# A state-space scan whose inputs are spread in bursts of four row groups and multiplied into SBUF

## The edit

The spreading of two pairs is one burst of four matmuls, one in each group of 32 rows, into the banks 0 to 3, issued once every two pairs. It waits until VectorE has made the products of the two pairs before. VectorE makes the two products of a burst one behind the other, from PSUM into `hid` in SBUF, with one drain behind both, and each scan then reads its product from `hid` and writes `hid` in place. So a product waits for the weighing that frees its `hid`, which the scan did before. The semaphores of `xd`, B and C become one, and `keep_busy` counts 4 units in every pair where it was 5 and 3 by turns (less the pair's other work).

```diff
-            def spread_u(k):
-
-                c, g, i, half = place(k)
+            def spread_two(q):
+
+                c, g, i, _ = place(2 * q)
                 pe.wait_ge(s_u, DG * c + g + 1)
-                if k >= 2:
-                    pe.wait_ge(s_scan, k - 1)
-                for x in range(2):
-                    r = slice(64 * half + 32 * x, 64 * half + 32 * x + 32)
-                    last = pe.matmul(ps[:, U_BANK[k % 2] + x, :], pick[r, K_U + i * P:K_U + (i + 1) * P], uT[c % 2][r, g, :],
+                if q:
+                    pe.wait_ge(s_prod, 2 * q)
+                for x in range(4):
+                    r = slice(32 * x, 32 * x + 32)
+                    last = pe.matmul(ps[:, x, :], pick[r, K_U + i * P:K_U + (i + 1) * P], uT[c % 2][r, g, :],
                                      start=True, stop=True)
                 last.then_inc(s_uf, 1)
...
-                units = 7 - 2 - (2 if n % 2 else 0) - sum(cost[job[0]] for job in todo)
+                units = 7 - 3 - sum(cost[job[0]] for job in todo)
...
-            for k in range(2):
-                spread_u(k)
+            spread_two(0)
             for k in range(NCH * PAIRS):
                 c, n = divmod(k, PAIRS)
-                if k + 2 < NCH * PAIRS:
-                    spread_u(k + 2)
+                if k % 2 == 0 and k + 2 < NCH * PAIRS:
+                    spread_two(k // 2 + 1)
...
-            def scan_pair(k):
+            def spread_inputs(k):
 
                 c, b = k // PAIRS, U_BANK[k % 2]
-                bx = ps[:, b:b + 2, :]
                 if k % PAIRS == 0:
-                    ve.wait_ge(s_bc, 2 * c + 1)
-                ve.wait_ge(s_uf, k + 1)
-                ve.tensor_tensor(bx, bx, Bt[c % 2].rearrange("p (a t) -> p a t", a=1).broadcast_to((P, 2, CN)), ALU.mult)
-                ve.drain()
-                ve.wait_ge(s_dec, 2 * k + 2)
+                    ve.wait_ge(s_low, 3 * c + 2)
+                if k % 2 == 0:
+                    ve.wait_ge(s_uf, k // 2 + 1)
                 if k >= 3:
                     ve.wait_ge(s_hc, k - 2)
-                ve.tensor_tensor_scan(hid[k % 3], dec[k % 3], bx.rearrange("p x t -> p (x t)"), 0.0, ALU.mult, ALU.add)\
+                ve.tensor_tensor(hid[k % 3].rearrange("p (x t) -> p x t", x=2), ps[:, b:b + 2, :],
+                                 Bt[c % 2].rearrange("p (a t) -> p a t", a=1).broadcast_to((P, 2, CN)), ALU.mult).then_inc(s_prod, 1)
+
+            def scan_pair(k):
+
+                if k % 2 == 0:
+                    spread_inputs(k)
+                    spread_inputs(k + 1)
+                    ve.drain()
+                ve.wait_ge(s_dec, 2 * k + 2)
+                ve.tensor_tensor_scan(hid[k % 3], dec[k % 3], hid[k % 3], 0.0, ALU.mult, ALU.add)\
                   .then_inc(s_scan, 1)
```

More of the change, by code:

```diff
@@ L215, in tower @@
         s_wfree = {b: sem(f"s_wfree{b}") for b in (4, 5, 7)}
-        s_hn, s_xT, s_sig, s_z, s_xd, s_bc = [sem(n) for n in ("s_hn", "s_xT", "s_sig", "s_z", "s_xd", "s_bc")]
+        s_hn, s_xT, s_sig, s_z, s_low, s_prod = [sem(n) for n in ("s_hn", "s_xT", "s_sig", "s_z", "s_low", "s_prod")]
         s_sp, s_dt, s_u = sem("s_sp"), sem("s_dt"), sem("s_u")
@@ L572, in weigh_hidden @@
                 if k % PAIRS == 0:
-                    pool.wait_ge(s_bc, 2 * c + 2)
+                    pool.wait_ge(s_low, 3 * c + 3)
                 pool.wait_ge(s_scan, k + 1)
@@ L741, in enter_low @@
                 act.activation(xd, ps[:, b, :], ACT.Copy).then_inc(s_wfree[b], 1)
-                act.drain().then_inc(s_xd, 1)
+                act.drain().then_inc(s_low, 1)
             def enter_steps(c, g):
@@ L762, in enter_bc @@
                 act.activation((Bt, Ct)[x][c % 2], ps[:, b, :], ACT.Copy).then_inc(s_wfree[b], 1)
-                act.drain().then_inc(s_bc, 1)
+                act.drain().then_inc(s_low, 1)
             def leave_scale(c):
@@ L1094, in enter_steps @@
             def enter_steps(c, g):
-                pe.wait_ge(s_xd, c + 1)
+                pe.wait_ge(s_low, 3 * c + 1)
                 b = seat("edt", c, g)
```

## What the kernel has to compute

```python
xdbl = jnp.einsum('bld,kd->blk', z, W_xproj)
dt_in, Bm, Cm = jnp.split(xdbl, [DT_RANK, DT_RANK + D_STATE], axis=-1)
dt = jax.nn.softplus(jnp.einsum('blr,dr->bld', dt_in, W_dt) + b_dt)
A_bar = jnp.exp(dt[..., None] * A)
Bx = (dt * z)[..., None] * Bm[:, :, None, :]
...
_, h = jax.lax.associative_scan(comb, (A_bar, Bx), axis=1)
y = jnp.einsum('blds,bls->bld', h, Cm) + D_skip * z
```

## Baseline

| what | before |
|---|---|
| median of 3 runs | 1625.37 us |
| profiled execution, its own time | 1638.02 us |
| its span | 1636.1 us |
| first scan starts, last scan starts | 100.9 us, 568.0 us |
| scans, mean of one | 96, 2287 ns |
| products with B, mean of one | 96, 1216 ns |
| weighings on GpSimd, mean of one | 96, 2352 ns |
| spreading, TensorE busy | 115.6 us |

### Its profile

How to read it: one execution, slowest core, us unless ns; L and a number is a source line. 1 busy time by engine, 2 the same in 40 slices (tenths; PEclk the granted TensorE clock), 3 DMA queues, 4 the chain that set the end, 5 groups by cost and what they waited for, 6 DMA issues and landing times.

```text
span 1636.1 us, 21680 instructions
## 1 busy us (share of the span) xinstructions
PE 1340.6 (82%) x6312; PEld 848.0 (52%) x6313; DVE 777.7 (48%) x1503; ACT 556.5 (34%) x943; POOL 536.2 (33%) x564
## 2 busy tenths in 40 slices
PE   0548799999899873699898487899999889999992
PEld 0223343353353463699798274574665745555551
DVE  1376589677687753111111644635446342333333
ACT  0355367766755310132222131513416011222220
POOL 5358789667675561011111000000000160112120
PEclk9969899899899885699999657788897889999996
DMA  6155165444443114799985200000000133545423
GB/s 134 19 135 129 46 176 129 121 110 109 124 123 94 40 59 122 220 281 267 251 256 172 77 1 1 1 0 0 0 1 0 75 113 117 175 138 161 152 79 128
DMA packets 69700, 177.33 MB, mean 108 GB/s; under 512 B 9952, under 2 KB 34272, under 8 KB 69440
## 3 DMA queue, kind: packets, MB, share of 16 engines
q1 hardware_dynamic: 41216, 137.01, 29.9%
q10 hardware_dynamic: 19584, 21.33, 5.0%
q0 software_dynamic: 8832, 18.17, 3.8%
HBM read 154.16 MB, written 22.31 MB: 108 GB/s over the span
## 4 chain that ended last, share of the span: by engine, by line
PE 59%; DVE 10%; issue 8%; POOL 7%; POOLq 5%; ACT 3%; DMA 3%; DVEq 2%; ACTq 1%; SPq 1%
PE ps L1043 33%; PE ps L1375 3%; PE ps L1475 3%; PE ps L1174 3%; PE ps L1357 3%; DVE arena L1797 3%; PE ps L1354 2%; PE ps L1355 2%; POOL ew_in L577 2%; PE ps L1188 2%; POOL ew_out L577 2%; PE ps L1365 1%; PE ps L1204 1%; DMA arena<-sorted 1%; PE ps L1467 1%
## 5 line engine op out<-in xcount | busy, mean ns | idle before, releaser
L1797 DVE TENSOR_TENSOR_SCAN arena<-arena,ps 128x1024 f32<-128x1024 f32 x96 | 219.5, 2287 | 39.0 <-ACT arena L834 14.6
L677 POOL DMA_INDIRECT token<-arena,ids_i x88 | 84.6, 961 | 425.2 <-DVEq L1956 213.1
L1043 PE MATMUL ps<-xTF,wreg 96*128 96x512 f32 x352 | 199.3, 712 | 8.2 <-DVE arena L2002 4.4
L1174 PE MATMUL ps<-arena,pick 32*128 32x512 f32 x384 | 115.6, 690 | 48.7 <-DVE arena L1797 36.8
L531 POOL TENSOR_SCALAR x_all<-row_f 128x4 f32<-128x4 f32 (+2 forms) x5 | 1.2, 243 | 435.4 <-DVEq L1717 435.4
L1043 PE MATMUL ps<-xT,wreg 96*128 96x512 f32 (+3 forms) x296 | 132.9, 597 | 7.5 <-DVEq L2017 5.4
L577 POOL TENSOR_TENSOR ew_in<-arena 128x1024 f32<-128x1024 f32 x48 | 112.6, 2352 | 68.6 <-PE ps L1188 41.2
L1792 DVE TENSOR_TENSOR ps<-ps,arena 128x1024 f32<-128x1024 f32 x96 | 116.7, 1216 | 38.2 <-PE ps L1174 36.9
L1043 PEld LDWEIGHTS ps<-xTF,wreg 96*128 96x128 f32 x352 | 73.9, 224 | 99.8 <-issue 88.7
L577 POOL TENSOR_TENSOR ew_out<-arena 128x1024 f32<-128x1024 f32 x48 | 112.5, 2352 | 28.8 <-PE ps L1188 15.0
L834 ACT ACTIVATE arena<-arena,wreg 128x508 f32<-128x508 f32 x128 | 84.5, 710 | 57.9 <-DVE arena L1797 32.1
(11 more groups left out here) (264 smaller groups left out, 2357.9 us busy)
## 6 DMA issues: line engine op xcount, KB each, us to landing
arena<-dt SPq DMA_DIRECT2D x64, 512.0 KB, 4.8
ew_in<-dt SPq DMA_DIRECT2D x32, 512.0 KB, 4.6
arena<-in_e_all SPq DMA_DIRECT2D x16, 896.0 KB, 5.4
ew_out<-in_e_out SPq DMA_DIRECT2D x20, 675.0 KB, 8.0
arena<-in_e_out SPq DMA_DIRECT2D x20, 675.0 KB, 8.0
arena<-in_e_low ACTq DMA_DIRECT2D x48, 256.0 KB, 2.6
ew_in<-in_e_in SPq DMA_DIRECT2D x20, 576.0 KB, 7.6
arena<-in_e_in SPq DMA_DIRECT2D x20, 576.0 KB, 7.3
```

What stands on the lines that cost most here:

```text
L677: pool.indirect_dma_start(token_rows[m], bass.IndirectOffsetOnAxis(ids_i[k][:, 0:1], 0), yb[k], None)\
L1043: last = pe.matmul(o, lhs, rhs, start=(n == 0), stop=(n == len(pairs) - 1))
L1174: last = pe.matmul(ps[:, U_BANK[k % 2] + x, :], pick[r, K_U + i * P:K_U + (i + 1) * P], uT[c % 2][r, g, :], start=True, stop=True)
L1797: ve.tensor_tensor_scan(hid[k % 3], dec[k % 3], bx.rearrange("p x t -> p (x t)"), 0.0, ALU.mult, ALU.add)\
```

## On the chip

Run time went up by 6.9%.

The changed kernel takes 1735.62 us (median of 4, 1732.21 to 1742.11) against 1626.51 us for the kernel before on the same chips (median of 4, 1618.12 to 1639.97). The ratio is 1.0695, with a 95% interval of 1.0654 to 1.0735: it is about 109 us slower. The profiled execution took 1742.11 us with a span of 1740.3 us, 104 us more than the span of the profiled execution before (1636.1 us).

What follows compares the result with a forecast made beforehand. The prediction took scans and GpSimd's SBUF-reading work as running one after the other: 557 us against 469, at least 88 more. With 20 us of hand-overs and 10 to 20 of waiting, about 120 us more gave 1745 us, range 1690 to 1795.

Steps and rivals of the forecast that it cites:

- The exclusion: Scan stage: a scan with both operands in SBUF and a GpSimd operation reading SBUF exclude each other for their whole length.
- The sum: Scan stage: at least 88 us from serial work, plus hand-overs and waiting stretches, about 120 us more in all.
- hand-overs between the engines: Scan stage: hand-overs at 48 bursts, estimated at 0.4 us each, add 20 us.
- stretches where both stand idle: At each chunk's turn: VectorE and GpSimd both wait for TensorE or ScalarE, estimated at 10 to 20 us.
- end-to-end term: Scan stage: scans and GpSimd's work must run one after the other, 557 us against 469 us, at least 88 us more.
- The shorter spreading: TensorE: half the bursts, each no longer than before, removes at most some 55 us of 115.6; hidden in the forecast time.
- its strongest way to a better time: Scan takes no part in the exclusion and half the saved spreading reaches the end: 1600 us; faster by over 1% 0.05.

## Looking back

### Why the prediction was right, and where its steps were off

The main cause of the loss is that the scan's second operand moved from PSUM to SBUF. A VectorE scan that reads two operands from SBUF and a GpSimd operation that reads SBUF then exclude each other: the mean scan went from 2287 to 2883 ns, the mean weighing (GpSimd's product of the states with C) from 2352 to about 2990 ns, and the stage of the scans from 469 to 574 us. Moving the products to SBUF and scanning there, with the spreading left by pairs, makes the kernel 122 us slower by itself (1752.87 against 1630.71 us). With the whole change made but the products kept in PSUM, the kernel takes 1659.43 us instead of 1735.62.

The Trainium skill states in "SBUF — State Buffer", section "Who interferes with whom", that a VectorE instruction with two SBUF inputs contends with a GpSimd instruction that reads SBUF, and not with one that only writes it. The trace agrees: the scan's mean was 2883 ns beside GpSimd's weighing and 2402 ns with the weighing replaced by fills.

- *The exclusion holds for the scan, for the whole length of either instruction.* The prediction took this from one small VectorE product that took 2.33 us beside a weighing and 0.22 us without. It was right: in the changed kernel two scans of 2.29 us take 6.59 us with a weighing run in between.
- *The sum came close partly by luck.* The prediction laid 219.5 us of scans and some 338 us of GpSimd's work end to end, 557 us where the scans had spanned 469, and added 20 us for hand-overs between the engines and 10 to 20 us for stretches where both stand idle. By the starts and ends in the trace, the scans or GpSimd were busy for 530 us of the stage's 574, and neither for 44 us. So the end-to-end term was 27 us too large, and the idle time was sized at less than half. The hand-overs cost nothing where they can be read one by one: from 324.32 to 333.06 us two scans and two weighings ran by turns in 8.74 us, where their undisturbed lengths add up to 9.28. The errors offset each other, and the total, forecast at 1745 us, came out at 1735.62.
- *The shorter spreading is not seen as a gain against the kernel before.* Where the granted clock was 1.00, the four-row-group burst does take what the two-group burst took (1.14 against 1.13 us); over all bursts it is 1.51 against 1.20 us of TensorE's busy time. The spreading fell by 43 us rather than the 55 us allowed for at most, while TensorE waited 106.9 us for products in that line. Whether part of the saving reached the end is not shown: with the products in SBUF, the kernel with bursts is 17 us faster than the one without (1735.62 against 1752.87).
- *What was missed: the burst costs something without the exclusion too.* The prediction knew only the loss from the exclusion and a possible gain from the burst; its strongest way to a better time, 1600 us without the exclusion, fails in this step. With the products in PSUM, and so without the exclusion, spreading in bursts was 29 us slower than spreading by pairs (1659.43 against 1630.71 us). A burst over both pairs of banks cannot run beside the scan that still reads one of them, and products waited 66.7 us for spreading, before 36.9 us. That this wait makes up all of the 29 us is not shown.
- *The two losses do not add.* 122 us for SBUF alone and 29 us for bursts alone make 109 us together. With the products in SBUF, scans or GpSimd were busy for about 530 us of the stage with bursts and without; what the bursts took off is time in which neither ran, 44 us with them and 56 without. Which wait became shorter is not settled.

### What to carry to other kernels

Before moving a VectorE operand from PSUM to SBUF, count how many SBUF operands the instruction will then have and what GpSimd does beside it. If it will have two while GpSimd reads SBUF, lay the work of both end to end: here that sum, 557 us, exceeded the stage of 469 us, and the stage grew to 574 us. A larger burst of matmuls can take work off TensorE, here 43 us, without a gain in time, and it gives up the alternation of banks that let the next spread run beside the current scan: 29 us were lost here with the products in PSUM.

### What the runs showed of the hardware that was not expected

A small GpSimd operation is held as long as a large one. In the timeline of the changed kernel, an operation on 4 elements per partition that takes 0.20 us alone took 2.04 us beside scans:

```profile
434.62 4.47 DVE L1803 TENSOR_TENSOR_SCAN arena<-arena 128x1024 f32<-128x1024 f32 x2
...
434.86 2.04 POOL L486 TENSOR_TENSOR p_work<-p_work 128x4 f32<-128x4 f32 x1
...
437.04 2.04 POOL L480 TENSOR_TENSOR p_work<-p_work 128x4 f32<-128x4 f32 x1
...
439.23 0.20 POOL L482 TENSOR_TENSOR p_work<-p_work 128x4 f32<-128x4 f32 x1
```

Each time the running scan came to its end first (the first at 436.91 us, the second at 439.09). Of 204 such small operations in the scan stage, the 27 that were issued during a scan took 1.98 to 2.24 us, and no other over 0.23 us. In the kernel before, 105 were issued during a scan, and none took over 0.23 us.

An indirect DMA issued by GpSimd, whose row indices lie in SBUF, was held too: 2.94 and 2.95 us for the two that were issued at the start of a scan, where the two issued outside a scan took 0.94 and 0.95. In the kernel before, three of the four of that stage were issued during a scan, which then had one operand in PSUM, and none took over 957 ns. Which part of the issue was held is not shown. The line of all of them before the change, then one in the changed kernel:

```profile
L442 POOL DMA_INDIRECT x_all<-in_seg_tab,seg_i x16: 942/946/957, 4.6 to 167.2; - x16
...
135.31 4.47 DVE L1803 TENSOR_TENSOR_SCAN arena<-arena 128x1024 f32<-128x1024 f32 x2
...
135.41 2.94 POOL L442 DMA_INDIRECT x_all<-in_seg_tab,seg_i  x1 [0.30 <-issue]
```

With TensorE busy 337 us instead of 434 from 80 to 580 us, its mean granted clock there fell from 0.88 to 0.78. The 96 matmul records of the projections (96x512) up to 580 us went from 668 to 764 ns on the mean, 7.8 us of busy time in all, while the other 256 of that line stayed at 728. How much of this reached the end is not shown.
